# Fused group norm, kv sums and output mix on 8 cores: regrouping the early projections, the norm arithmetic and the accumulation

### What is the reference?

```python
# x: (8, 256, 128, 128), w_qkv: (768, 256), 16 heads of 16 channels
y = group_norm(x, G=32, eps=1e-5)                 # over 8 channels and all pixels
q, k, v = split(einsum('bchw,oc->bhwo', y, w_qkv) + b_qkv, heads=16)
k = layernorm(k) * kln_w + kln_b                  # over the 16 of a head, std with ddof=1
v = layernorm(v) * vln_w + vln_b                  # (t - mean) / (std + 1e-5)
kv = einsum('bnhd,bnhe->bhde', k, v) / n          # n = 16384 pixels
out = x + einsum('bnhd,bhde->bnhe', q, kv)        # back in (b, c, h, w)
```

### Which lines change?

Eight early units instead of six, so 16 early steps instead of 12, at another spacing; half 1 of 16 units instead of 8 is loaded a second time, because its first place is overwritten or lent out. The first early unit is normalised and split in two halves of 256 pixels, the low part of its first half on VectorE. In the window of the early steps ScalarE normalises most units and GpSimd only two. The three small operations that make the matrix of v (l_mat) go from VectorE to GpSimd. Roots, epsilon, product of norms and reciprocal are done for two steps at once, and so is the accumulation; for that kv gets 6 buffers, the norms 4, and the accumulation stands five steps behind. Four matrices that are used only at the end share the space of the output buffers. The second held projection (half 0 of step 1) moves behind the start of step 1.

```diff
-KVS = 5
-LAG = 4
-SIGS = 3
+KVS = 6
+LAG = 5
+SIGS = 4
 YS = 4
 OUTS = 8
 MIX_BANKS = 6
 
-EARLY_UNITS = [3, 8, 13, 18, 23, 28]
+EARLY_UNITS = [1, 5, 9, 13, 17, 21, 25, 29]
 EARLY = 2 * len(EARLY_UNITS)
-EARLY_APART = 5
+EARLY_APART = 4
 BIAS_AHEAD = 3
-L_MAT_AT = 28
 
 
...
 SCALE_ROWS_AT = CHORE_AT[4:8]
-RELOADED = 8
+RELOADED = 16
 KEPT = UNITS - RELOADED
 AHEAD = 1
...
-BY_VECTOR = 1
+BY_VECTOR = (0,)
+BY_POOL = (3, 6)
 PRELUDE = 3
...
+
+
+def normed_as(q):
+
+    mine = BY_VECTOR if q in BY_VECTOR else BY_POOL if q in BY_POOL else \
+        [i for i in range(len(JOBS)) if i not in BY_VECTOR and i not in BY_POOL]
+    return list(mine).index(q) + 1
 
...
+            pool.wait_ge(setup_norms_kept, 1)
+            pool.wait_ge(value_tables_in, 16 * PACKS)
+            per_pack = [P, 2, PACK]
+            nc.gpsimd.tensor_tensor(l_scales, norms_kept[:, 0, :, :], value_tables[:, 0:1, :].to_broadcast(per_pack),
+                                    ALU.mult).then_inc(setup_l_scales, 1)
+            nc.gpsimd.tensor_tensor(l_shifts, norms_kept[:, 1, :, :], value_tables[:, 1:2, :].to_broadcast(per_pack),
+                                    ALU.mult).then_inc(setup_l_shifts, 1)
+            pool.wait_ge(setup_l_scales, 1)
+            pool.wait_ge(setup_l_shifts, 1)
+            nc.gpsimd.tensor_tensor(l_mat[:, :, :], l_scales, l_shifts, ALU.add).then_inc(setup_lmat, 1)
+
             pool.wait_ge(setup_alpha, 1)
...
+                tok = slice(STEP if q == 0 else 0, UNIT)
                 pool.wait_ge(hi_ready, q + 1)
-                nc.gpsimd.tensor_tensor(y_lo(u, a), ys[:, q % YS, :], y_hi(u, a), ALU.subtract).then_inc(split_ready, 1)
-
-            def sigmas(s):
-                pool.wait_ge(sigma_ready, s + 1)
-                i = s % KVS
-                nc.gpsimd.tensor_tensor(kv[:, i, :, :, J], sigma[:, s % SIGS, :, :],
-                                        eps_h[:, None, :].to_broadcast([P, GT, 2 * HEADS]),
+                nc.gpsimd.tensor_tensor(y_lo(u, a)[:, tok], ys[:, q % YS, tok], y_hi(u, a)[:, tok],
+                                        ALU.subtract).then_inc(split_ready, 1)
+
+            def sigmas(b):
+                pool.wait_ge(sigma_ready, b + 1)
+                i, j = 2 * b % KVS, 2 * b % SIGS
+                k_and_v = kv[:, i:i + 2, :, :, J].rearrange("p s t h -> p (s t) h")
+                nc.gpsimd.tensor_tensor(k_and_v, sigma[:, j:j + 2, :, :].rearrange("p s t h -> p (s t) h"),
+                                        eps_h[:, None, :].to_broadcast([P, 2 * GT, 2 * HEADS]),
                                         ALU.add).then_inc(pool_sig, 1)
-                pool.wait_ge(pool_sig, s + 1)
-                nc.gpsimd.tensor_tensor(sig_kv[:, s % SIGS, :, :], kv[:, i, :, 0:HEADS, J],
-                                        kv[:, i, :, HEADS:, J], ALU.mult).then_inc(sig_kv_ready, 1)
+                pool.wait_ge(pool_sig, b + 1)
+                nc.gpsimd.tensor_tensor(sig_kv[:, j:j + 2, :, :].rearrange("p s t h -> p (s t) h"),
+                                        k_and_v[:, :, 0:HEADS], k_and_v[:, :, HEADS:], ALU.mult)\
+                    .then_inc(sig_kv_ready, 1)
 
             def scale_v(s):
-                pool.wait_ge(inv_ready, s + 1)
+                pool.wait_ge(inv_ready, s // 2 + 1)
                 i = s % KVS
                 v = kv[:, i, :, HEADS:, :]
...
-                if q + 1 < len(WINDOW_JOBS):
-                    normalise_here(q + 1)
                 low(q)
+                if q + 2 in BY_POOL:
+                    normalise_here(q + 2)
 
             for q in range(len(WINDOW_JOBS), len(WINDOW_JOBS) + PRELUDE):
                 low(q)
-            for w in range(STEPS + 1):
-                for q in jobs_at(w - 1) if w else []:
+            for w in range(STEPS + 2):
+                for q in jobs_at(w - 1) if 0 < w <= STEPS else []:
                     low(q)
-                if w >= 2:
-                    scale_v(w - 2)
-                if 1 <= w < STEPS - 1:
-                    sigmas(w - 1)
+                if w >= 3:
+                    scale_v(w - 3)
+                if w >= 2 and w % 2 == 0 and w < STEPS:
+                    sigmas(w // 2 - 1)
 
         @block.scalar
...
-                else:
-                    act.wait_ge(normed, q - len(WINDOW_JOBS) + 1)
+                act.wait_ge(normed_by_pool if q in BY_POOL else normed, normed_as(q))
                 nc.scalar.activation(y_hi(u, a), ys[:, q % YS, :], ACT.Copy).then_inc(hi_ready, 1)
+
+            def high_in_halves():
+
+                u, a = JOBS[0]
+                for t, ready in enumerate((half_hi, hi_ready)):
+                    tok = slice(t * STEP, (t + 1) * STEP)
+                    act.wait_ge(half_normed, t + 1)
+                    nc.scalar.activation(y_hi(u, a)[:, tok], ys[:, 0, tok], ACT.Copy).then_inc(ready, 1)
 
             def keep_early(e):
...
+
+            def roots_of_two(b):
+                act.wait_ge(summed, 2 * b + 2)
+                t = sigma[:, 2 * b % SIGS:2 * b % SIGS + 2, :, :]
+                nc.scalar.activation(t, t, ACT.Sqrt, scale=1.0 / (D - 1)).then_inc(sigma_ready, 1)
...
-            for q in range(window):
+            high_in_halves()
+            for q in range(1, window):
+                if q not in BY_VECTOR and q not in BY_POOL:
+                    normalise(q)
                 high(q)
-                while q >= BY_VECTOR and kept < min(2 * q - 2, EARLY):
+                while kept < min(2 * q - 2, EARLY - 2):
                     keep_early(kept)
                     kept += 1
             group_std(1)
-
-
-            act.wait_ge(scale_ready, 2)
             for t in range(2):
+                keep_early(EARLY - 2 + t)
+                act.wait_ge(scale_ready, 2)
                 tok = slice(t * STEP, (t + 1) * STEP)
                 nc.scalar.activation(y_hi(0, 1)[:, tok], first_x[:, tok], ACT.Identity, scale=y_scale[:, 1:2],
...
-                if w >= 1:
-                    roots(w - 1)
+                if w >= 2 and w % 2 == 0:
+                    roots_of_two(w // 2 - 1)
                 for q in jobs_at(w):
                     high(q)
...
-            def invert(s):
-                dve.wait_ge(sig_kv_ready, s + 1)
-                dve.reciprocal(sig_kv[:, s % SIGS, :, :], sig_kv[:, s % SIGS, :, :]).then_inc(inv_ready, 1)
+            def invert(b):
+                dve.wait_ge(sig_kv_ready, b + 1)
+                both = sig_kv[:, 2 * b % SIGS:2 * b % SIGS + 2, :, :]
+                dve.reciprocal(both, both).then_inc(inv_ready, 1)
 
             wide = [P, 2, P // PACK, PACK]
...
-            unit_stats(0, range(16, L_MAT_AT))
-            dve.wait_ge(setup_norms, 1)
-            dve.wait_ge(value_tables_in, 16 * PACKS)
-            per_pack = [P, 2, PACK]
-            own(dve.tensor_tensor(l_scales, norms_spread[:, 0, :, :], value_tables[:, 0:1, :].to_broadcast(per_pack), ALU.mult))
-            own(dve.tensor_tensor(l_shifts, norms_spread[:, 1, :, :], value_tables[:, 1:2, :].to_broadcast(per_pack), ALU.mult))
-            dve.tensor_tensor(l_mat[:, :, :], l_scales, l_shifts, ALU.add).then_inc(setup_lmat, 1)
-            unit_stats(0, range(L_MAT_AT, UNITS))
+            unit_stats(0, range(16, UNITS))
 
...
-            for q in range(BY_VECTOR):
-                dve.tensor_scalar(ys[:, q, :], place(*JOBS[q]), gmean[:, 0:1], y_scale[:, 0:1], ALU.subtract,
-                                  ALU.mult).then_inc(normed_by_vector, 1)
+            for t in range(2):
+                tok = slice(t * STEP, (t + 1) * STEP)
+                dve.tensor_scalar(ys[:, 0, tok], place(*JOBS[0])[:, tok], gmean[:, 0:1], y_scale[:, 0:1], ALU.subtract,
+                                  ALU.mult).then_inc(half_normed, 1)
+            dve.wait_ge(half_normed, 2)
+            dve.wait_ge(half_hi, 1)
+            dve.tensor_tensor(y_lo(*JOBS[0])[:, 0:STEP], ys[:, 0, 0:STEP], y_hi(*JOBS[0])[:, 0:STEP],
+                              ALU.subtract).then_inc(half_split, 1)
             unit_stats(1, range(UNITS))
             channel_stats(1)
...
-                if w >= 2:
-                    invert(w - 2)
+                if w >= 3 and w % 2 == 1:
+                    invert((w - 3) // 2)
                 if w in CHORE_AT:
...
-                pe.wait_ge(split_ready, e // 2 + 1)
+                if e == 0:
+                    pe.wait_ge(half_split, 1)
+                else:
+                    pe.wait_ge(split_ready, e // 2 + 1)
                 if e >= 2:
...
-            unread(13)
-            for e in range(EARLY):
+            unread(10)
+            for e in range(EARLY - 2):
                 project_early(e)
             mean_over_group(1)
+            project_early(EARLY - 2)
             square_over_group(1)
+            project_early(EARLY - 1)
             project_held(0)
-            project_held(1)
 
             for s in range(STEPS):
+                if s == 1:
+                    project_held(1)
```

(42 more changed lines are left out.)

### What does the profiler show before the change?

The page is one execution under the profiler, slowest core; times in us unless marked ns, Lnnn a source line. Parts: engine busy times, 40 slices in busy tenths (PEclk is TensorE's granted clock), DMA queues, the critical chain, the costliest instruction groups (busy, mean ns, idle before and its releaser), DMA issues.

```text
span 343.4 us, 8201 instructions; the slowest of 8 cores (335.4 to 343.4 us)
## 1 busy us (share of the span) xinstructions
PE 319.0 (93%) x3415; PEld 158.3 (46%) x3415; DVE 216.8 (63%) x318; ACT 216.1 (63%) x348; POOL 198.4 (58%) x284
## 2 busy tenths in 40 slices
PE   6762979999999999999999999999989999999996
PEld 6721434444444444544444444444454444444443
DVE  0589798478889989989999998889950000000000
ACT  1032146689778886988887978874406456565564
POOL 4107299649989999999998999997600000000000
PEclk9655798898899999999999999999999889999999
DMA  6999998000001202100000000000005445555555
GB/s 136 316 323 327 329 327 299 6 0 3 2 2 63 63 2 64 29 37 3 2 2 2 2 4 3 3 2 2 2 2 205 167 180 190 207 208 194 213 200 199
DMA packets 16125, 37.06 MB, mean 108 GB/s; under 512 B 2128, under 2 KB 3160, under 8 KB 16088
## 3 DMA queue, kind: packets, MB, share of 16 engines
q1 hardware_dynamic: 15728, 36.49, 31.1%
q10 hardware_dynamic: 360, 0.04, 0.1%
HBM read 19.75 MB, written 16.78 MB: 106 GB/s over the span
## 4 chain that ended last, share of the span: by engine, by line
PE 47%; POOL 31%; DVE 14%; DMA 3%; ACT 2%; issue 2%; SPq 0%; DVEq 0%; ACTq 0%
POOL kv L465 12%; POOL xw L449 10%; PE prod L998 5%; PE prod L997 5%; PE prod L996 5%; PE prod L926 5%; PE prod L928 5%; PE prod L927 5%; DVE kv L741 3%; POOL sig_kv L458 3%; POOL kv L454 3%; DVE sigma L747 3%; PE blend L996 3%; PE blend L997 3%; PE blend L998 3%; DMA early<-in_w_qkv 3%
## 5 line engine op out<-in xcount | busy, mean ns | idle before, releaser
L926 PE MATMUL prod<-w_hi,xw 128*128 128x480 f16 x224 | 84.2, 376 | 0.7 <-DVE kv L741 0.6
L571 ACT ACTIVATE sq<-kv 128x960 f32<-128x960 f32 x63 | 63.3, 1004 | 34.2 <-DVE sigma L747 33.8
L927 PE MATMUL prod<-w_lo,xw 128*128 128x480 f16 x224 | 83.7, 374 | 0.0
L928 PE MATMUL prod<-w_hi,xw 128*128 128x480 f16 x224 | 83.6, 373 | 0.0
L747 DVE TENSOR_REDUCE sigma<-sq 128x64 f32<-128x960 f32 x63 | 71.9, 1141 | 0.3 <-ACT sq L571 0.3
L465 POOL TENSOR_TENSOR kv<-kv,sig_kv 128x512 f32<-128x512 f32 x63 | 66.7, 1059 | 8.2 <-DVE sig_kv L753 7.2
L449 POOL TENSOR_TENSOR xw<-ys,xw 128x512 f16<-128x512 f32 x55 | 63.8, 1161 | 7.4 <-ACT xw L557 7.3
L741 DVE TENSOR_TENSOR kv<-prod,bias 128x960 f32<-128x960 f32 (+1 forms) x53 | 58.8, 1111 | 7.4 <-PE prod L928 6.8
L588 ACT ACTIVATE kv<-prod,shift,out_scale 128x512 f32<-128x512 f32 (+1 forms) x42 | 32.3, 772 | 23.1 <-PE prod L998 23.1
L651 DVE BATCH_NORM_STATS2 stats<-xw 128x6 f32<-128x512 f32 x55 | 33.7, 678 | 11.8 <-DMA xw<-in_x 11.8
L557 ACT ACTIVATE xw<-ys 128x512 f16<-128x512 f32 x55 | 33.8, 616 | 5.9 <-POOL ys L472 4.8
(11 more groups left out here) (180 smaller groups left out, 392.1 us busy)
## 6 DMA issues: line engine op xcount, KB each, us to landing
out<-kv SPq DMA_DIRECT2D x63, 256.0 KB, 2.1
xw<-in_x SPq DMA_DIRECT2D x27, 512.0 KB, 17.7
early<-in_x SPq DMA_DIRECT2D x4, 512.0 KB, 3.4
kv<-in_x SPq DMA_DIRECT2D x3, 512.0 KB, 19.6
early<-in_w_qkv SPq DMA_DIRECT2D x1, 768.0 KB, 9.1
kv<-in_x SPq DMA_DIRECT2D x3, 256.0 KB, 19.2
xw<-in_x SPq DMA_DIRECT2D x1, 256.0 KB, 19.9
out<-kv SPq DMA_DIRECT2D x2, 128.0 KB, 1.9
```

Source lines behind the costliest of these rows:

```text
L571: nc.scalar.activation(squares_at(s).rearrange("p (t h j) -> p t h j", t=GT, j=J)[:, tiles, :, :], kv[:, s % KVS, tiles, :, 0:J], ACT.Squa ...
L926: pe.matmul(o, hi, w_hi[:, a, :], start=first, stop=False)
L927: pe.matmul(o, hi, w_lo[:, a, :], start=False, stop=False)
L928: return pe.matmul(o, lo, w_hi[:, a, :], start=False, stop=last)
```

### What were the times without the change?

| | |
|---|---|
| time, median of 2 runs | 346.3 us |
| the profiled execution: time / span of its slowest core (7) | 345.08 us / 343.4 us |
| spans of the 8 cores | 335.4 to 343.4 us |
| mean granted TensorE clock, cores 0 to 3 / 4 to 7 (medians) | 0.959 / 0.935 |
| busy over the span: TensorE, VectorE, ScalarE, GpSimd | 93%, 63%, 63%, 58% |
| chain that ended last, by engine | PE 47%, GpSimd 31%, VectorE 14% |
| line 741, VectorE adds the bias, 128x960, x53 | 1,111 ns each |
| line 753, VectorE reciprocal, 128x32, x62 | 347 ns each |
| line 546, ScalarE normalises a unit, x47 | 799 ns each |
| line 557, ScalarE writes the high part, x55 | 616 ns each |
| line 1035, matmuls whose result nobody reads, before the early steps | 13 |

### What did the forecast say?

TensorE was taken to set the pace: 2.73 becomes about 2.65 us a step, 5 us; counted whole, the end comes 5 to 6 us sooner, less perhaps 1 us friction. Forecast 341.0 us, range 335.5 to 345.5.

### Faster or slower?

The edit cost 5.6% of the run time.

The changed kernel takes 365.1 us (median of 11 runs, 362.8 to 366.0) where the kernel before takes 345.8: a ratio of 1.056 (95% interval 1.049 to 1.063), slower by some 19 us. The forecast was 341.0 us.

What follows compares the result with a forecast made beforehand.

Steps and rivals of the forecast that it cites:

- the pace taken as the largest load: 64 steps: TensorE sets the pace, mean 2.61 us with 16 early steps; 2.73 becomes about 2.65 us, 5 us.
- The risk that was named: Accumulating in pairs: TensorE waits for scaled v at every pair, pace 0.2 us above 2.73, about 358 us; slower by over 2% 0.07.
- The price of width: GpSimd norms in the 64 steps: width costs little, merged pair about 0.72 us for two steps where 1.24 went.
- the 0.2 assumed: VectorE in the 64 steps: about 0.2 us a step for its share of a merged reciprocal, within 2.45 us.
- drops to third: 64 steps: GpSimd falls from first to third in load, about 2.47 us a step alone, behind TensorE and VectorE.
- The window: Early steps: first early matmul near 42.7 us instead of 45.14; the 64 steps start some 4.4 us later.
- the four more early steps break even: Early window: four more early steps cost 6.8 us, 2.4 us back; 5 us less TensorE work in the 64 steps.
- the 5 of the forecast: 64 steps: four more early steps take 4 x 1.26 = 5 us of TensorE work out of them.
- The 5 us that the forecast still expected: Whole kernel: end 5 to 6 us sooner, friction between three engines takes perhaps 1 us of it.
- The second sum: TensorE's work counted whole, first early matmul to last accumulation: an end 5 to 6 us sooner.
- The tail was put at nothing: After the 64 steps: the forecast gave no change for the tail and called the output phase untouched.

### Why was the prediction wrong?

**Main cause.** The change closes a loop of waits around all engines, and the loop, at 2.96 us a step where TensorE's own work is 2.61, is what makes the kernel slower: the 64 steps took 181.0 us for 169.0 (core 0). It scales v one GpSimd turn later than before, because the norms are made for two steps at once, and it accumulates two steps behind every second projection, so the second step of each pair still has only four projections between its own and its accumulation. Its way through bias add, sums, square, root, epsilon, product, reciprocal, two low parts and two scalings takes longer than four projections. TensorE stops, everything behind it stops too, and four steps take 11.7 to 12.0 us instead of the 10.5 that TensorE needs. With the accumulation alone put back to single steps, five behind, the ratio fell from 1.056 to 1.0016 and the steps to 162.6 us; with only the order of the scalings on GpSimd changed, to 1.0107; with the norms alone put back to single steps, to 1.0091. Three different cuts through the same loop each give back 15 to 19 us.

**The step that failed: the pace taken as the largest load.** The forecast took GpSimd's, TensorE's and VectorE's work per step, found TensorE largest with 2.61 us, and set the pace at 2.65. That holds where enough steps are in flight: with the accumulation alone put back to single steps TensorE does set the pace, 2.62 us a step over 100 us. In the changed kernel the pace was 2.96, since the time of one way through the engines, divided by the steps in flight, was larger than any load. What could have been read beforehand: in the kernel before, the wait for v at the accumulation was already there (from 100 to 240 us, 1.8 us on TensorE and 11.2 us at its weight loads), so the lag was just enough; the change delayed v by a turn and left the lag of every second step where it was.

**The risk that was named.** The forecast named TensorE waiting for the scaled v at every pair as the way to a slower kernel, with 358 us, and gave slower 0.07. The mechanism is the one that came; the 358 us were 7 us short of the 365.1, and the chance should have come from counting the projections between a step and its accumulation, for the even and the odd step apart. The pace rose by 0.2 us or a little more as that sentence supposed; the tail (4.6 us longer) and the later start (3.2) made up the rest.

**The price of width.** A merged pair of the two small GpSimd operations was put at 0.72 us; it takes 0.466 + 0.411 = 0.88 us for 1.24 before. From 64 to 128 elements the epsilon goes from 326 to 466 ns, 2.2 ns an element; 0.03 us from 64 to 32 elements compared two different operations. The Trainium skill, page "GPSIMD Engine Reference", section 3.1, gives about 2.6 cycles an element for two inputs, with section 1's clock of 1.2 GHz an estimate of 2.2 ns. The trace agrees for the epsilon, and not for the product of the norms, which goes from 296 ns for 32 elements to 411 for 64, 3.6 ns an element. VectorE's merged reciprocal takes 0.55 us, 0.275 a step for the 0.2 assumed. With the accumulation alone put back to single steps GpSimd still drops to third as forecast (busy 55.3 us of the 60 from 110 to 170 us on core 0, VectorE 56.3, TensorE 60.0), so this mis-sizing did not decide the result.

**The window.** The first early matmul was forecast at 42.7 us and came at 42.2; the steps were to start 4.4 us later and did so by 3.2 us (4.2 on core 0). The first early matmul itself falls anywhere from 40.9 to 44.4 us on the eight cores of the changed kernel, and from 42.4 to 45.4 before, so a single core's start carries some luck. That the four more early steps break even can be true only if TensorE sets the pace afterwards, and was not shown. With norms and accumulation both put back to single steps, GpSimd sets the pace, the steps take 168.9 us for 169.0 (core 0), and the rest of the change costs 1.4%. With the accumulation alone put back, going from 16 early steps to 12 lengthened the steps by 2.5 us and not by the 5 of the forecast.

**The 5 us that the forecast still expected.** They don't come even with the loop opened, and the forecast's own terms don't give them. Its pace of 2.65 takes 5 us off the steps, its later start puts 4.4 us back, and 0.6 us is left; for 341.0 us the steps would have had to give 9.4. The second sum that was to support the 5 us, TensorE's work counted whole, doesn't come to 5 or 6 us either: 64 steps at 2.61 for 2.73 take 7.7 us off, the earlier first matmul 2.4, and the four early steps put 6.8 back, which leaves 3.3. With the accumulation alone put back to single steps, against the kernel before (core 0 of each): start of the steps +4.8 us, steps 162.6 for 169.0, so 6.4 us gained, tail 14.0 for 10.6, together +1.8. The tail was put at nothing without a reason: with paired norms v of step 60 makes TensorE wait 3.5 us there, where its longest wait in the tail was 0.6 before. With the norms alone put back to single steps the tail is 10.6 to 11.8 us and that wait 1.0 us (core 0).

**The second load of x and the other moves.** The 19 us aren't theirs: the durations in the steps are those of before within 3%, and the kernels that keep them and open the loop lie at 1.0016 to 1.0142. What each of them costs by itself, within the 1.4% with norms and accumulation both put back, was not measured.

### What carries over to other kernels?

Before merging or delaying a stage in a pipeline of several engines, compute two numbers: the largest load per step, and the time of one step's way through all engines, in each engine's own order of work, divided by the steps that may be in flight; the larger is the pace. Do it for each member of a batch apart, since the last one of a pair has the least slack. Where the loop binds, order counts for more than work: another order of instructions on GpSimd, with none taken away, gave back 15 us.

### What did the runs show that was not expected?

- A wait of 3.5 us on TensorE in the tail was followed by nine matmuls at 0.40 us each (granted clock 0.69, then 0.63), so the filler matmuls that stand there took 3.7 us for 2.0. With the accumulation put back to single steps, leaving them out brought the output forward by 1.7 us on one core and by 0.2 to 0.4 us on the seven others, with a granted clock of 0.68 in the fold that follows (1.00 with them, core 6), and the time did not change (ratio 1.0019 for 1.0016).
- With 12 early steps and the first early unit in two halves, TensorE had work for 5.3 of the 10 us from 60 to 70 us and stood 4.7 us waiting for VectorE's statistics of half 1, and the 64 steps started no sooner than with 16 (first square at 77.5 us for 77.1, core 0): with so few early steps the window ends by these statistics.
- The 64 steps took nearly the same on all cores of a kernel, 162.6 us on each of the eight with the accumulation put back to single steps, although their start differed by 2.6 us from core to core.
